# A two-layer Mamba and convolution kernel: GpSimd takes states in pairs, nine of sixteen states are turned, and all orders are laid out anew

## The chip, the cores and the metric

The kernel runs on one core of one Trainium2 chip. The metric is the device time of one execution in microseconds (us), as the median of several runs. The kernel before takes 832.44 us (three runs, 832.38 to 833.9).

The core's engines work side by side, each through its own list of instructions in order: TensorE (PE), VectorE (DVE), ScalarE (ACT), GpSimd (POOL), and SyncE (SP), which here only issues DMA transfers. They meet through semaphores. An instruction that waits holds back all that stands behind it on its engine.

## What is computed

An input x of 4 x 128 x 32 x 32 goes through two Mamba blocks whose outputs are added to x, and then through a residual block of two 3x3 convolutions with one-bit weights, batch norm and ReLU. Nearly all the time goes to the two Mamba blocks:

```python
xz = einsum('bld,ed->ble', x, W_in); xc, z = split(xz, 2, axis=-1)
xc = silu(causal_conv_of_4_taps(xc) + conv_b)
dbc = einsum('ble,re->blr', xc, W_x)              # 8 columns for dt, 16 for B, 16 for C
dt = softplus(einsum('blr,er->ble', dbc[..., :8], W_dt) + b_dt)
A = -exp(A_log)                                   # 256 channels x 16 states
def step(h, inp):
    dt_t, B_t, C_t, x_t = inp
    h = exp(dt_t[:, :, None] * A) * h + (dt_t * x_t)[:, :, None] * B_t[:, None, :]
    return (h, einsum('bdn,bn->bd', h, C_t))
y = (transpose(ys) + xc * D_skip) * silu(z)
out = einsum('ble,de->bld', y, W_out)
```

## The kernel before

The Mamba work is cut into 16 items k (4 images x 2 chunks of 512 tokens x 2 blocks). An item has 16 states; global state n = 16 k + s. Channels lie on partitions, 256 of them as two halves, so one state of one item is a tile of 128 x 1024. For each state four steps follow one another:

- a decay exp(dt A), two ACT activations (`plain_decays`, L713, L721; `turned_decays`, L724, L732),
- an input u B with u = dt xc. A *plain* state gets it from a POOL multiplication of u with a row of B spread over all partitions (`times_b`, L621, L634). A *turned* state gets it in the token layout: four ACT activations multiply `u_tok` with a column of `b_tok` (`products`, L742, L752), and eight PE transposes turn the result into PSUM (`turn_input`, L1149, L1158),
- the scan over the tokens, one DVE instruction (`scan`, L955, L967),
- the output, scan times a spread row of C, on POOL for the states of `POOL_C` (`times_c`, L637, L643), on DVE for the others (L970, L977). PE then adds the state up in PSUM (`sum_states`, L1168, L1165).

The buffers set the distance between these steps. `state` has `SLOTS` = 9 tiles; tile n is free when state n - 9 has been summed (`wait_slot_free`, L348). PSUM has two `pair` buffers of two banks; pair n % 2 holds the decay of a plain or the input of a turned state, and is free when state n - 2 has been scanned, or, where DVE makes the output, when that is made (`wait_pair_free`, L338). Three `product` buffers are free when the third state turned before has left them.

Beside the states of item k, item k + 1 is prepared (`prepare` on PE L1194, ACT L762, POOL L646): `project` (taps, L1126), xc, `project_z`, gate, dbc, dt, u, and the token copies `b_tok` and `u_tok`. ACT needs tables for that: one for silu, back to exp, one for softplus, back to exp, so four table loads an item (L768, L784, L791, L797). dbc is 40 rows x 512 columns; SP stores its 32 rows of B and C to DRAM (`store_rows`, L544) and spreads them over the partitions (`spread_b`, `spread_c`, L561 to L573), waiting in order for the readers of the item before. PE shares the banks `work[0]` and `work[1]` among taps, z, dbc, dt, the token copies and the output pieces.

The order on each engine comes from tables by slot s of 16 (L64 to L92: `PE_TURNS`, `PE_SUMS`, `POOL_B`, `ACT_DECAYS` and so on), and each engine walks the slots. On DVE the order is scan 0 to 15 with each output right behind its scan; `post` (gating, L980) stands behind scan 4, `add_output` (the result of two blocks onto the image, L994) behind slot 13. The last item has more turned states (`LAST_TURNED`, L100) and nearly all outputs on POOL. After it come the last gating, batch norm, and the convolutions.

The states of an item before: turned 1, 3, 6, 7, 10, 13, 14, 15; outputs on POOL 0, 1, 2, 3, 7, 8, 10, 12, 14, 15 (L54 to L58).

Of the kernel before, what the change touches and what calls it, by code (L numbers as in the profile page):

```python
# [44 lines left out]
SLOTS = 9  # L45
# [17 lines left out]

PE_TAPS = {13: ((2, 0),), 14: ((2, 1),), 1: ((1, 2), (1, 3)), 3: ((1, 4), (1, 5), (1, 6), (1, 7))}  # L64
PE_OUT = {8: (0,), 10: (1,)}
PE_LAST_OUT = 2
DVE_LAST_OUT = 4
PE_TURNS = {1: (3,), 4: (6,), 5: (7,), 8: (10,), 11: (13,), 12: (14,), 13: (15,), 15: (17,)}
PE_SUMS = {0: (-4, -3), 2: (-2,), 3: (-1,), 4: (0,), 6: (1, 2), 8: (3, 4), 9: (5,), 10: (6, 7), 11: (8,), 12: (9,),
           13: (10,), 15: (11,)}  # L70
POOL_B = {0: (4,), 1: (5,), 5: (8, 9), 8: (11, 12), 12: (16,), 13: (18,)}
ACT_DECAYS = {1: (2,), 3: (4,), 4: (5,), 7: (8,), 8: (9,), 9: (11,), 10: (12,), 15: (16,)}
ACT_TURNED = {2: (3, 6), 4: (7,), 8: (10,), 9: (13,), 13: (14,), 14: (15, 17)}
ACT_EARLY = {6: (13,), 13: (15,), 15: (17,)}
# [12 lines left out]
POOL_U = 8

LATE_SUMS = sum(e < 0 for states in PE_SUMS.values() for e in states)
DVE_POST = 4  # L90
DVE_OUT = 13

POST_INSIDE = True
AT_KERNELS = (12, 15)
ACT_RATES = 2
ACT_THIRD = 2
ACT_DIAGONAL = 3

LAST_DVE = (5, 15)
LAST_POST = 5  # L100
LAST_TURNED = tuple(sorted(TURNED + (4, 5, 9, 12)))
LAST_DECAYS = {1: (2, 3), 2: (4, 5), 3: (6,), 4: (7,), 6: (8, 9), 7: (10,), 9: (11, 12), 10: (13,), 12: (14,), 13: (15,)}
LAST_PRODUCTS = {0: (5,), 1: (6,), 3: (7,), 4: (9,), 5: (10,), 7: (12,), 8: (13,), 10: (14,), 12: (15,)}
# [11 lines left out]


def ahead(n):
    return LAST - NST + LAST_TURNED[2] if n == LAST - NST + TURNED[2] else n

# [17 lines left out]

def pool_outputs(n):
    m = min(n, LAST - NST)
    return before(POOL_C, m) + sum(s not in LAST_DVE for s in range(n - m))  # L140


def dve_outputs(n):
    return n - pool_outputs(n)
# [1279 lines left out]
```

## Time and profile before

| | before |
|---|---|
| median of 3 runs | 832.44 us (832.38 to 833.9) |
| span of the profiled execution | 828.0 us; the page gives no other time of that execution |
| busy PE / DVE / ACT / POOL | 757.3 / 747.6 / 728.6 / 706.3 us |
| granted TensorE clock, mean | 0.979 |

A row of the order of time gives start, duration, engine, line, operation, output and inputs, and in brackets the idle time before it with what ended it. Starts are from the beginning of the span. Neighbours on one engine can overlap a little, so what an instruction costs a full engine is read from start to start. PE records two entries for each float32 matmul.

### The profile page before, as it was taken

To read this page: it belongs to the slowest core of one execution; us is meant where nothing else is said; L and a number is where in the kernel's file an instruction comes from. 1 tells how busy PE (TensorE), PEld (TensorE's weight loads), DVE (VectorE), ACT (ScalarE), POOL (GpSimd) and SP (SyncE) were. 2 spreads that over 40 slices of the span, in tenths; PEclk is the share of its full clock that TensorE was granted. 3 is DMA by queue.
4 is the path that set the end of the run, shared out by engine and by line. 5 is a ranking of instruction groups with operands and counts; after the bars stand their busy time and mean duration, and the time that the engine had idled before them with its cause. 6 is when DMAs were issued, how large, how long until landed. Compare 5 with 4: busy or idle time off the path is not lost.

```text
span 828.0 us, 13175 instructions
## 1 busy us (share of the span) xinstructions
PE 757.3 (91%) x4542; PEld 380.7 (46%) x4542; DVE 747.6 (90%) x483; ACT 728.6 (88%) x1313; POOL 706.3 (85%) x333
## 2 busy tenths in 40 slices
PE   8888989898999999998989999999999897899998
PEld 5534333343344444444343444344444444547876
DVE  4899999999999999999999999999999999995141
ACT  5999999999999999999999999999999999965050
POOL 0669999999999999999999999999999999980000
PEclk9999999999999999999999999999999999999999
DMA  7826170726162433526170716252443526100011
GB/s 203 307 71 220 38 265 29 259 72 252 58 213 96 174 136 101 203 103 212 40 270 26 257 52 243 92 209 100 150 159 92 208 69 224 52 1 1 1 39 63
DMA packets 39146, 110.97 MB, mean 134 GB/s; under 512 B 7244, under 2 KB 9384, under 8 KB 39080
## 3 DMA queue, kind: packets, MB, share of 16 engines
q1 hardware_dynamic: 37724, 109.84, 38.1%
q8 instruction: 36, 0.59, 0.3%
q10 hardware_dynamic: 1356, 0.29, 0.2%
q14 instruction: 30, 0.25, 0.1%
HBM read 106.97 MB, written 3.15 MB: 133 GB/s over the span
## 4 chain that ended last, share of the span: by engine, by line
DVE 46%; issue 22%; PE 15%; ACT 14%; POOL 2%; DMA 1%; DVEq 0%; ACTq 0%; POOLq 0%
DVE state L967 21%; DVE bank L967 19%; PE bank L1394 8%; ACT product L752 4%; ACT bank L721 3%; ACT state L732 3%; PE bank L1165 2%; DVE state L977 2%; PE bank L1158 1%; ACT L791 1%; POOL state L634 1%; ACT dt L796 1%; PE bank L1144 1%; POOL state L643 1%; PE bank L1262 1%
## 5 line engine op out<-in xcount | busy, mean ns | idle before, releaser
L643 POOL TENSOR_TENSOR state<-state,wide 128x1024 f32<-128x1024 f32 x164 | 384.9, 2370 | 3.0 <-DVE state L967 2.9
L634 POOL TENSOR_TENSOR state<-u,wide 128x1024 f32<-128x1024 f32 x123 | 290.1, 2372 | 8.0 <-PE bank L1165 5.9
L1165 PE MATMUL bank<-state,ident 64*64 64x512 f32 x2048 | 264.7, 628 | 8.2 <-POOL state L643 8.1
L967 DVE TENSOR_TENSOR_SCAN state<-state,bank 128x1024 f32<-128x1024 f32 x100 | 225.5, 2268 | 0.3 <-PE bank L1158 0.3
L752 ACT ACTIVATE product<-u_tok,b_tok 128x256 f32<-128x256 f32 x528 | 219.1, 497 | 0.8 <-PE bank L1158 0.2
L1158 PE MATMUL bank<-ident,product 128*128 128x128 f32 x1056 | 143.7, 280 | 49.3 <-ACT product L752 26.1
L1158 PEld LDWEIGHTS bank<-ident,product 128*128 128x128 f32 x1056 | 115.2, 142 | 143.6 <-issue 83.7
L721 ACT ACTIVATE bank<-dt,a_neg 128x512 f32<-128x512 f32 x248 | 160.3, 677 | 19.7 <-DVE state L967 13.1
L732 ACT ACTIVATE state<-dt,a_neg 128x512 f32<-128x512 f32 x264 | 171.5, 710 | 0.0
L967 DVE TENSOR_TENSOR_SCAN state<-bank,state 128x1024 f32<-128x1024 f32 x64 | 145.2, 2269 | 1.0 <-ACT bank L721 1.0
L967 DVE TENSOR_TENSOR_SCAN bank<-bank,state 128x1024 f32<-128x1024 f32 x60 | 137.0, 2283 | 0.8
L1165 PEld LDWEIGHTS bank<-state,ident 64*64 64x64 f32 x2048 | 67.8, 137 | 123.6 <-issue 108.0
L1144 PE MATMUL bank<-x_t,w_tap 128*128 128x512 f32 x256 | 120.5, 603 | 0.2 <-DVE w_tap L519 0.2
L977 DVE TENSOR_TENSOR state<-bank,wide 128x1024 f32<-128x1024 f32 x92 | 112.5, 1223 | 8.4 <-DVE bank L967 0.5
L1144 PEld LDWEIGHTS bank<-x_t,w_tap 128*128 128x128 f32 x256 | 44.6, 188 | 63.3 <-issue 63.3
L967 DVE TENSOR_TENSOR_SCAN bank<-state,bank 128x1024 f32<-128x1024 f32 x32 | 72.9, 2278 | 0.5 <-PE bank L1158 0.5
L1394 PE MATMUL bank<-wide 128*128 128x512 f32 (+1 forms) x288 | 67.4, 395 | 2.4 <-ACT wide L871 1.4
L1394 PEld LDWEIGHTS bank<-wide 128*128 128x128 f32 x288 | 54.2, 189 | 15.7 <-issue 1.7
L657 POOL TENSOR_TENSOR u<-dt,xc 128x1024 f32<-128x1024 f32 x15 | 35.4, 2362 | 2.5 <-POOL state L634 2.5
L1219 PE MATMUL bank<-dbc,w_dt 8*128 8x512 f32 x64 | 31.7, 613 | 0.3 <-ACT dbc L686 0.3
L1209 PE MATMUL bank<-xc,w_x 128*40 128x512 f32 x64 | 30.6, 600 | 0.0
L1192 PE MATMUL bank<-x_t,w_z 128*128 128x512 f32 x64 | 30.2, 592 | 0.0
(99 smaller groups left out, 496.0 us busy)
## 6 DMA issues: line engine op xcount, KB each, us to landing
wide<-bc_rows SPq DMA_DIRECT2D x176, 512.0 KB, 6.2
wide<-bc_rows SPq DMA_DIRECT2D x32, 256.0 KB, 3.6
x_t<-in_x_dram SPq DMA_DIRECT2D x4, 512.0 KB, 4.8
out_dram<-x_t SPq DMA_DIRECT2D x8, 256.0 KB, 2.0
k_room<-in_L_conv_w_dram SPq DMA_DIRECT2D x2, 576.0 KB, 5.8
bc_rows<-dbc SPq DMA_DIRECT2D x16, 64.0 KB, 1.6
state<-in_L_conv_W_in_dram SPq DMA_DIRECT2D x2, 256.0 KB, 3.8
x_tok<-in_x_dram ACTq DMA_DIRECT2D x1, 256.0 KB, 3.6
```

The source lines that it names most:

```text
L634: pool.tensor_tensor(tile(n), u[:, :, :], over_halves(b_wide[:, PLAIN.index(s), :]), ALU.mult).then_inc(plain_input, 1)
L643: pool.tensor_tensor(tile(n), tile(n), over_halves(c_wide[:, n % NST, :]), ALU.mult).then_inc(output_pool, 1)
L657: pool.tensor_tensor(u[:, :, :], dt[m][:, :, :], xc[m][:, :, :], ALU.mult).then_inc(u_ready, 1)
L721: act.activation(pair[n % PAIRS][:, h, :], dt[k % 2][:, h, :], ACT.Exp, scale=a_neg[k % 2][:, h, s:s + 1]).then_inc(plain_decay, 1)
L732: act.activation(tile(n)[:, h, :], dt[k % 2][:, h, :], ACT.Exp, scale=a_neg[k % 2][:, h, s:s + 1]).then_inc(turned_decay, 1)
L752: act.activation(product[j % PRODUCTS][:, blk, :], u_tok[:, blk, :], ACT.Identity, scale=b_tok[k % 2][:, blk, s:s + 1]).then_inc(product_r ...
L967: dve.tensor_tensor_scan(flat(target), flat(decay), flat(source), 0.0, ALU.mult, ALU.add).then_inc(scanned, 1)
L977: dve.tensor_tensor(tile(n), pair[n % PAIRS], over_halves(c_wide[:, s, :]), ALU.mult).then_inc(output_dve, 1)
L1144: mm = pe.matmul(by_sequence(work[h]), w_tap[k % 2][:, h, tap, :], chunk_of(k, tap), start=(tap == 0), stop=(tap == KCONV - 1))
L1158: mm = pe.transpose(pair[n % PAIRS][:, h, 128 * blk:128 * blk + 128], product[j % PRODUCTS][:, blk, 128 * h:128 * h + 128], ident[:, :])
L1165: return pe.matmul(y_sum[64 * h:64 * h + 64, b, :], weights[rows, :], source[rows, h, :], start=first, stop=last)
L1394: mm = pe.matmul(by_row(bank[n])[:, dst, :], k_exact[layer][:, q, :], shifted(part, q)[:, src, 0:W], start=(q == TAP_ORDER[0] and part == ...
```

## The change

`state` gets a tenth slot. Nine states are turned (1, 3, 6, 7, 8, 9, 12, 14, 15). POOL makes eleven outputs, ten of them as five pairs (0,1), (2,3), (4,5), (9,10), (11,12), and 13 alone; DVE makes 6, 7, 8, 14, 15. Of the seven plain inputs POOL makes (4,5) and (10,11) as pairs, and 0, 2, 13 alone. A pair is one instruction over two slots; its semaphore counts once. In the last item outputs go one by one, and only inputs (4,5) are a pair.

dbc is made as two halves of 256 columns, on partitions 0 to 39 and 64 to 103, each by a matmul into 64 rows of PSUM; dt likewise from two row groups into two banks. SP stores two pieces of rows for one. W_dt is loaded twice per block, so that it lies on both row groups.

ACT loads three tables an item (silu, softplus, exp): products run while the silu table is in, and no plain decay stands between gate and dt. The slot tables are replaced by an order written out per engine. DVE's and POOL's whole orders are below, and ACT's; of PE's, the parts that the text uses. `sum` is `sum_states`, `turn` is `turn_input`.

```diff
-SLOTS = 9
+SLOTS = 10
-TURNED = (1, 3, 6, 7, 10, 13, 14, 15)
+TURNED = (1, 3, 6, 7, 8, 9, 12, 14, 15)
-POOL_C = (0, 1, 2, 3, 7, 8, 10, 12, 14, 15)
+POOL_C = (0, 1, 2, 3, 4, 5, 9, 10, 11, 12, 13)
-B_GROUPS = ((0,), (2,), (4, 5), (8, 9), (11, 12))
+B_GROUPS = ((0,), (2,), (4, 5), (10, 11), (13,))
+C_PAIRS = ((0, 1), (2, 3), (4, 5), (9, 10), (11, 12))
-LAST_TURNED = tuple(sorted(TURNED + (4, 5, 9, 12)))
+LAST_TURNED = tuple(sorted(TURNED + (10, 11, 13)))
 # store_rows (SP)
-                sp.dma_start(bc_rows[k % 2], dbc[0:BC, :]).then_inc(rows_stored, 16)
-                sp.wait_ge(rows_stored, 16 * (k + 1))
+                for a in range(2):
+                    sp.dma_start(bc_rows[k % 2][:, THALF * a:THALF * (a + 1)],
+                                 dbc[64 * a:64 * a + BC, :]).then_inc(rows_stored, 16)
+                sp.wait_ge(rows_stored, 32 * (k + 1))
 # POOL, times_b and times_c
-                pool.tensor_tensor(tile(n), u[:, :, :], over_halves(b_wide[:, PLAIN.index(s), :]),
+                for m in group:
+                    wait_slot_free(pool, m)
+                pool.tensor_tensor(tiles(group), u_for(len(group)), rows(b_wide, PLAIN.index(s), len(group)),
                                    ALU.mult).then_inc(plain_input, 1)
-                pool.tensor_tensor(tile(n), tile(n), over_halves(c_wide[:, n % NST, :]),
+                pool.tensor_tensor(tiles(group), tiles(group), rows(c_wide, group[0] % NST, len(group)),
                                    ALU.mult).then_inc(output_pool, 1)
 # POOL, the order of an item (n = 16 k); times_c(n) of a pair's second state makes both
+                times_b(n + 4)
+                times_c(n + 1)
+                times_c(n + 3)
+                times_c(n + 5)
+                times_b(n + 10)
+                times_b(n + 13)
+                make_u(k + 1)
+                times_b(n + NST)
+                times_c(n + 10)
+                times_c(n + 12)
+                times_c(n + 13)
+                times_b(n + NST + 2)
 # ACT, the order of an item (then = n + 16)
+                decays(n + 4)
+                decays(n + 5)
+                act.preload_act_table_set("silu_and_others")
+                make_xc(k + 1, 0)
+                products(n + 8)
+                make_xc(k + 1, 1)
+                gates(k + 1, 0)
+                products(n + 9)
+                products(n + 12)
+                gates(k + 1, 1)
+                copy_dbc(k + 1)
+                products(n + 14)
+                act.preload_act_table_set("softplus")
+                make_dt(k + 1)
+                act.preload_act_table_set("exp_and_others")
+                decays(n + 10)
+                decays(n + 12)
+                decays(n + 11)
+                copy_b_tok(k + 1)
+                products(n + 15)
+                decays(n + 14)
+                decays(n + 13)
+                copy_u_tok(k + 1, 0)
+                decays(n + 15)
+                copy_u_tok(k + 1, 1)
+                decays(then + 1)
+                products(then + 1)
+                products(then + 3)
+                decays(then + 3)
+                decays(then)
+                products(then + 6)
+                decays(then + 6)
+                decays(then + 7)
+                decays(then + 2)
+                decays(then + 8)
+                products(then + 7)
+                decays(then + 9)
 # DVE, the order of an item
+                scan 0, 1, post(k - 1, 0), 2, 3, post(k - 1, 1), 4, 5, 6, times_c 6, scan 7, 8,
+                times_c 7, 8, scan 9, 10, 11, 12, 13, 14, times_c 14, scan 15, add_output(k), times_c 15
 # PE, the order of an item
+                turn 3, taps 2, 3, 7 of item k + 1, sum 0, turn 6, project_z(k + 1, 0), sum 1, turn 7,
+                project_dbc(k + 1), project_z(k + 1, 1), turn 8, sum 2, 3, project_dt(k + 1), turn 9, sum 4,
+                turn_b(k + 1), sum 5, 6, 7, 8, turn 12, output_piece, turn_u(k + 1, 0), output_piece,
+                turn_u(k + 1, 1), turn 14, sum 9, taps 4, 5 of item k + 2, turn 15, sum 10, 11, 12, 13,
+                turn 17, sum 14, 15, taps 0, 1, 6 of item k + 2
 # PE, project_dbc and project_dt (before: one matmul of 512 columns per half of the channels)
+                        mm = pe.matmul(work[0][64 * a:64 * a + 64, 0:THALF], w_x[m][:, h, :],
+                                       xc[m][:, h, THALF * a:THALF * (a + 1)], start=(h == 0), stop=(h == HALVES - 1))
+                        mm = pe.matmul(work[a][:, THALF * h:THALF * (h + 1)], w_dt[k % 2][rows, 128 * h:128 * h + 128],
+                                       dbc[rows, :])
```

Before the first item's slots ACT now also makes decays 2, 3, 6, 7, 8, 9 and products 3, 6, 7, and only then decays 4 and 5.

## Rows read from the trace of the kernel before

**Rows 1.** The page's first part: busy time of each engine over the span

```profile
PE 757.3 (91%) x4542; PEld 380.7 (46%) x4542; DVE 747.6 (90%) x483; ACT 728.6 (88%) x1313; POOL 706.3 (85%) x333
```

**Rows 2.** Stretches of one item: PE, PEld, DVE, ACT, POOL busy, granted clock, DMA

```profile
287.63:332.11 44.48, 41.98 (x260) 19.22 (x256) 43.54 (x26) 42.87 (x79) 44.25 (x21) 0.96 0.40 137
...
376.55:421.00 44.45, 40.77 (x256) 18.84 (x256) 43.87 (x26) 43.12 (x80) 44.22 (x21) 1.00 0.40 141
```

**Rows 3.** Order of time, POOL: start us, duration us, instruction

```profile
344.38 4.68 POOL L643 TENSOR_TENSOR state<-state,wide 128x1024 f32<-128x1024 f32 x2
349.02 2.35 POOL L634 TENSOR_TENSOR state<-u,wide 128x1024 f32<-128x1024 f32 x1
```

**Rows 4.** Groups on POOL, whole span: count | busy us, mean ns | idle before

```profile
L643 POOL TENSOR_TENSOR state<-state,wide 128x1024 f32<-128x1024 f32 x164 | 384.9, 2370 | 3.0 <-DVE state L967 2.9
...
L657 POOL TENSOR_TENSOR u<-dt,xc 128x1024 f32<-128x1024 f32 x15 | 35.4, 2362 | 2.5 <-POOL state L634 2.5
...
L671 POOL MEMSET wide<- 128x512 f32 x1 | 0.5, 525 | 0.0
...
L1413 POOL MEMSET const-float32-1.0<- 128x1 f32 x1 | 0.1, 99 | 0.0
```

**Rows 5.** Order of time, DVE, inside one item

```profile
355.28 1.21 DVE L977 TENSOR_TENSOR state<-bank,wide 128x1024 f32<-128x1024 f32 x1
356.41 2.29 DVE L967 TENSOR_TENSOR_SCAN bank<-bank,state 128x1024 f32<-128x1024 f32 x1
358.80 1.23 DVE L977 TENSOR_TENSOR state<-bank,wide 128x1024 f32<-128x1024 f32 x1
...
383.28 4.46 DVE L967 TENSOR_TENSOR_SCAN state<-state,bank 128x1024 f32<-128x1024 f32 x2
```

**Rows 6.** Order of time, ACT, inside one item

```profile
342.43 3.29 ACT L752 ACTIVATE product<-u_tok,b_tok 128x256 f32<-128x256 f32 x8
345.62 1.28 ACT L721 ACTIVATE bank<-dt,a_neg 128x512 f32<-128x512 f32 x2
...
349.90 1.30 ACT L721 ACTIVATE bank<-dt,a_neg 128x512 f32<-128x512 f32 x2 [0.51 <-DVE state L967]
...
355.31 1.28 ACT L768 ACT_TABLE_LOAD   x1
...
364.89 0.57 ACT L686 ACTIVATE dbc<-bank 40x512 f32<-40x512 f32 x1
```

**Rows 7.** Groups on ACT in one item, 376.55 to 421.0: the plain decays

```profile
L721 ACT ACTIVATE bank<-dt,a_neg 128x512 f32<-128x512 f32 x16 | 10.3, 676 | 1.2 <-DVE state L967 0.9 <-DVE state L977 0.3
```

**Rows 8.** Order of time, PE: two sums at the lower clock, then an item's dbc

```profile
324.90 3.28 PE L1165 MATMUL bank<-state,ident 64*64 64x512 f32 x16
...
362.25 1.91 PE L1209 MATMUL bank<-xc,w_x 128*40 128x512 f32 x4
364.09 1.95 PE L1165 MATMUL bank<-state,ident 64*64 64x512 f32 x16
...
368.07 1.06 PE L1158 MATMUL bank<-ident,product 128*128 128x128 f32 x8
```

**Rows 9.** Order of time, first item (ACT, DVE) and last item (DVE)

```profile
27.82 1.71 ACT L752 ACTIVATE product<-u_tok,b_tok 128x256 f32<-128x256 f32 x4
...
42.43 2.28 DVE L967 TENSOR_TENSOR_SCAN bank<-bank,state 128x1024 f32<-128x1024 f32 x1
...
76.93 2.27 DVE L967 TENSOR_TENSOR_SCAN state<-bank,state 128x1024 f32<-128x1024 f32 x1
...
698.89 2.26 DVE L967 TENSOR_TENSOR_SCAN state<-bank,state 128x1024 f32<-128x1024 f32 x1
...
704.32 2.29 DVE L967 TENSOR_TENSOR_SCAN state<-bank,state 128x1024 f32<-128x1024 f32 x1 [0.98 <-ACT bank L721]
```

**Rows 10.** The page's sixth part: transfers, KB each, median us to landing

```profile
wide<-bc_rows SPq DMA_DIRECT2D x32, 256.0 KB, 3.6
...
bc_rows<-dbc SPq DMA_DIRECT2D x16, 64.0 KB, 1.6
```

More of the change, by code:

```diff
@@ L135, in by_pool, with c_group, b_group, plain_inputs @@
     return n % NST in POOL_C if n < LAST - NST else n % NST not in LAST_DVE
+def c_group(n):
+    pairs = C_PAIRS if n < LAST - NST else LAST_PAIRS
+    return next((tuple(n - n % NST + s for s in p) for p in pairs if n % NST in p), (n,))
+def b_group(n):
+    group = next(q for q in B_GROUPS if n % NST in q)
+    return tuple(m for m in (n - n % NST + s for s in group) if not is_turned(m))
 def pool_outputs(n):
-    m = min(n, LAST - NST)
-    return before(POOL_C, m) + sum(s not in LAST_DVE for s in range(n - m))
+    return sum(by_pool(m) and c_group(m)[0] == m for m in range(n))
+def plain_inputs(n):
+    return sum(not is_turned(m) and b_group(m)[0] == m for m in range(n))
 def dve_outputs(n):
-    return n - pool_outputs(n)
+    return sum(not by_pool(m) for m in range(n))
 def mamba_conv_kernel(nc, t, out):
@@ new lines, in gates, with make_xc, copy_dbc @@
+                wait(act, z_mm, 2 * k + h + 1)
+                act.activation(gate[k % 2][:, h, :], z_place(k)[h], ACT.Silu).then_inc(gate_ready, 1)
+            def make_xc(k, h):
+                wait(act, u_ready, k - 1)
+                wait(act, taps_mm, 2 * k + h + 1)
+                if k == 0:
+                    act.wait_ge(*copied(4))
+                act.activation(xc[k % 2][:, h, :], work[h], ACT.Silu, bias=conv_b[k % 2][:, h:h + 1]).then_inc(xc_ready, 1)
+            def copy_dbc(k):
+                wait(act, dbc_mm, 2 * k + 2)
+                wait(act, rows_stored, 32 * k)
+                copy(dbc[:, :], work[0][:, 0:THALF]).then_inc(dbc_ready, 1)
@@ L850, in _ @@
+            for s in range(NST):
+                for e in LAST_DECAYS.get(s, ()):
+                    decays(LAST - NST + e)
+                for e in LAST_PRODUCTS.get(s, ()):
+                    products(LAST - NST + e)
+            wait(act, plain_input, plain_inputs(LAST))
             for n in range(2):
@@ L890, in _ @@
             dve.memset(least[:, :], -A_LEAST).then_inc(zeros, 1)
+            for m in range(2):
+                dve.memset(w_x[m][:, :, XROWS:], 0.0).then_inc(zeros, 1)
             def scale_taps(m):
@@ new lines, in project_dt @@
+            def project_dt(k):
+                wait(pe, dbc_ready, k + 1)
+                if k == 0:
+                    pe.wait_ge(*copied(6))
+                for h in range(HALVES):
+                    for a in range(2):
+                        if h == 0 and a == 1:
+                            wait(pe, gate_ready, 2 * k + 2)
+                        rows = slice(64 * a + BC, 64 * a + XROWS)
+                        mm = pe.matmul(work[a][:, THALF * h:THALF * (h + 1)], w_dt[k % 2][rows, 128 * h:128 * h + 128],
+                                       dbc[rows, :])
+                        if h == HALVES - 1:
+                            mm.then_inc(dt_mm, 1)
@@ new lines, in turn_b @@
+            def turn_b(k):
+                wait(pe, dt_ready, HALVES * (k + 1))
+                for blk in range(BLOCKS):
+                    rows = slice(blk // 2 * 64, blk // 2 * 64 + BC)
+                    if k == 0 and blk == 2:
+                        pe.wait_ge(b_tok_mm, 1)
+                    mm = pe.transpose(b_tok_place(k)[:, blk // 2, blk % 2 * BC:blk % 2 * BC + BC],
+                                      dbc[rows, blk % 2 * 128:blk % 2 * 128 + 128], ident[rows, rows])
+                    if blk % 2 == 1:
+                        mm.then_inc(b_tok_mm, 1)
@@ new lines, in _ @@
+            project_dbc(0)
+            for g in GROUPS_AT_DBC:
+                transposes(g)
+            project_dt(0)
+            turn_b(0)
+            pe.wait_ge(k_summed, 2)
+            pe.matmul(work[0][:, 128:130], ones[:, :], k_abs[:, :])
+            for g in GROUPS_AT_B_TOK:
+                transposes(g)
+            turn_u(0, 0)
+            turn_u(0, 1)
+            for g in GROUPS_AT_U_TOK:
+                transposes(g)
+            pe.wait_ge(*copied(EARLY_GROUPS - 1))
+            for g in GROUPS_AHEAD:
+                transposes(g)
```

590 lines of the change are left out of this document (290 added, 300 removed).

## The prediction

> **What bounds the kernel now.** I read the page's first part, then the busy time period by period, then the order of time engine by engine. [rows 1] is an average over unlike stages; [rows 2] is the stage that matters. There an item takes 44.45 us, and in it POOL is busy 44.2, DVE 43.5 to 43.9, ACT 42.9 to 43.1, PE 40.8 to 42.0 us. So all four are nearly full, and two are full. POOL starts a new instruction every 2.32 us ([rows 3]: two from 344.38, the next at 349.02). DVE idles only the 0.1 us between a scan and the product that reads it [rows 5]: by starts, a scan behind a scan costs 2.19 (4.46 for two, the second lasting 2.27), a scan with its own product next 2.39, a product 1.13. ACT waits 1.2 us an item, always before a plain decay [rows 7], at most 0.51 at once [rows 6], for the pair buffer that DVE frees; its work is 44.45 - 1.2 = 43.2. Fourteen periods, 76.93 to 698.89, are 622 of the 828 us [rows 9]; before them lie setup and a slower first item, behind them the last item and the convolution, 129.1. So I work out one period and multiply by 14.
>
> **POOL.** Before: 10 outputs, 8 inputs, u: 19 tiles, 19 x 2.32 = 44.1, and 0.37 for memset and waits. After: 11 outputs, 7 inputs, u: 19 tiles again, in 12 instructions, of which 7 take two tiles (five outputs, two inputs). So POOL gains only the fixed part d of an instruction, seven times. No two-input operation of another size is in the trace. The least d: the operand patterns get a level more; an instruction with a repeated operand takes 2.370 us, u without one 2.362 [rows 4], 0.01 per repeated operand, so d may be -0.03. The most: a memset of one element takes 0.10, of 512 0.53 [rows 4], that is 0.8 ns per element and 0.10 fixed; two inputs may cost a little more, I say 0.15. Some of it hides already, since durations of 2.37 start 2.32 apart. I take d = 0.10 as the nearest row: POOL needs 44.45 - 7 x 0.10 = 43.75 (43.4 to 44.66).
> The Trainium skill (GPSIMD Engine Reference, section 3.1) gives 4497 ns for an addition of this kind on 2048 elements; an estimate from it is d = 2 x 2.32 - (4.50 - 0.05) = 0.19 and POOL at 43.1. No row here shows it.
>
> **DVE.** Five outputs of its own (6, 7, 8, 14, 15) for six: -1.13. Of the six, five stand right behind their scan; of the five, two do (6 and 14), since 7 goes behind scan 8 and 15 behind the image addition: 3 x 0.2 = -0.6. So 44.45 - 1.75 = 42.7.
>
> **ACT.** One state more is turned: its decay costs the same two activations, its four products are new, 1.60 ([rows 6]: eight between 342.43 and 345.62). One table load less, -1.28. The dbc copy on 256 columns for 512: 0.57 before [rows 6], between half and all of it, I take 0.37: -0.2. Split xc and gate pairs cost 0.1 at most, dt has as many elements. ACT's work becomes 43.2 + 1.6 - 1.3 - 0.2 = 43.3. It has 1.2 us of waits now and room for some 0.45 after; that is the thin place.
>
> **PE.** One more turn, +1.0. dbc and dt fill halves of the array that work together: half of 1.84 saved at each (dbc: 362.25 to 364.09), -1.8, if they overlap as the quarters of a sum do (eight records in 0.97, where dbc's four take 1.84) [rows 8]; if not, +0. It idles 2.5 us and more in the period, so this is no term, but its order matters: what is queued behind a wait there is late.
>
> **SP and memory.** Two stores of rows for one, one issue more (0.3 us), landing 1.6, then a one-row load of 3.6 [rows 10]. In the order below dbc is copied at 19.7, so B of state 0 is there by 25.7; POOL wants it at 29. One state fewer is loaded. Two more small loads on ACT's queue at the start end before its first wait. Nothing on the path.
>
> **One period, laid by hand**, clock from the start of scan 0, DVE at the intervals above: scans 3, 4, 5, 6, 9, 10, 15 at 7.1, 9.9, 12.1, 14.3, 24.5, 26.7, 39.0; outputs 6, 7, 8 at 16.7, 22.2, 23.3; next scan 0 at 42.7. POOL starts inputs (4,5) at p, outputs (0,1) at p + 4.5, (2,3) p + 9.1, (4,5) p + 13.6, inputs (10,11) p + 18.2, u p + 25.1, input 0 p + 27.6, outputs (9,10) p + 29.9 to p + 34.4, 13 until p + 41.3. POOL never waits if outputs (4,5) find scan 5 done (14.4), so if p is above 0.9. DVE is held by POOL where PE's order is sum 9, two taps, turn 15: p + 34.4 + 0.97 + 1.84 + 1.0 + 0.3 of handing on = p + 38.5, when scan 15 can start. DVE's spare, 43.75 - 42.7 = 1.05, is used up there when p is 1.5. So the period settles with POOL full, 0.6 from its own first wait. ACT: plain decay 5 waits for scan 3 (9.4); from there decay 5, table, xc, gate, four sets of products (8, 9, 12, 14), dbc, two tables, dt and decay 10 add up to 16.7, done at 26.2; scan 10 wants it at 26.7. Turn 9 starts when output 7 is done (23.4) and ends at 24.7, 0.2 late, inside DVE's spare. POOL is the longest; I add 0.05 for such holds: **43.8 us** a period.
>
> **Ends.** First item: decays 7, 8, 9 and 7's products (5.3 us) come ahead of plain decay 4 on ACT. Before, it was done in time for scan 4 at 42.43; by ACT's new order from its first products (27.82) it ends at 44.2, and decay 10 at 62.2 with DVE ready for scan 10 at 61.1 [rows 9]. Against 1.75 of DVE work saved I get +1.5 (0 to +2.5). Last item: DVE held 0.98 for decay 2 (704.32) and less for two turns [rows 9]. Decay 2 is now issued earlier, and two inputs on POOL are one instruction at the start. I take -1.3 (-1.8 to 0). Tail unchanged.
>
> **Sum.** 14 x (43.8 - 44.45) = -9.1; +1.5; -1.3: -8.9. The profiled span of 828.0 becomes 819.1. The page gives no time beside its span; the median of the runs, 832.44, is 4.4 above it, so 832.44 - 8.9 = **823.5**.
>
> **Rivals.** *A pair sheds more than 0.15.* Then POOL falls under ACT's 43.3; period 43.4 by ACT: 14 x -1.05 + 0.2 = -14.5, 818. For it: an operation with two inputs has more to set up than a memset. Against: the 0.05 that is hidden already. By the Trainium skill's figure above this is the case.
> *The pair sheds nothing*, and the change does not do what it says on the engine that is full: period 44.45, DVE held for POOL, 832.44 + 0.2 = 832.6. For it: part of the fixed cost is hidden back to back, perhaps all.
> *ACT's waits grow (slower).* Seven plain decays wait for a pair buffer; six of them (5, 10, 11, 13, next 0 and 2) stand on my clock less than 1.3 us from the scan or output that frees it, where now three wait. At 0.4 each, the mean now (1.2 for three), 43.3 + 2.4 = 45.7, 14 x 1.25 + 0.2: 850. It decides from 44.45 - 43.3 = 1.15 us of waits an item; at 1.7 it is 840. For it: ACT gets the most work and has the least spare. Against: on the clock only decay 5 really waits (0.6), and an ACT that is late finds its buffers free.
> An aggravation of any case: the granted clock is 0.96 in one period and 1.00 in another, 0.03 apart in length [rows 2]: a stretch at 1.2 GHz among 2.4, right behind dt, where two sums take 3.28 instead of 1.95 [rows 8]. PE's spare swallows these 1.3 now; in front of turn 15 it would not.
>
> **How the numbers follow.** Forecast 0.50 (819 to 829: period 43.5 to 44.2), more from the pair 0.20 (815 to 819), nothing from it 0.10 (831 to 834), ACT's waits 0.20 (835 to 850). Faster and slower mean by more than 0.2% (1.7 us), what a measurement here can tell from no change: faster 0.70, same 0.10, slower 0.20. The range 815 to 840 takes in the least d (period 44.7, 836) and half of the last case.
>
> **What would show it.** Right: pairs on POOL 4.5 to 4.6 us start to start, u every 43.8, POOL with no wait but the one before u; scan 15 waiting about 1 us for turn 15; three tables an item; ACT waiting under 0.6. Wrong: pairs at 4.64 or more; POOL waiting before outputs (2,3) or (4,5), which means that DVE came late, and then who held it: a decay, so ACT; or turn 6, 9 or 15 with PE idle before it, so an order that waits for POOL too early.

## The result, and the profile after

The changed kernel takes 827.79 us (median of 7 runs, 827.01 to 831.0) against 832.44 (829.56 to 834.68, 7 runs): a ratio of 0.9957, 95% interval 0.9939 to 0.9975. It is faster, as forecast and inside the range, but by 0.43% and not by 1.1%. The profiled execution's own time is 827.01, the fastest of the seven, with a span of 825.2, so 1.8 us lie around the span; the span before was 828.0. One execution of 860.98 us (below, the first item's order on ACT) and two of the kernel before fell into a slower state with a lower granted clock and are left out of ranges and ratios.

First the page's first part, to be read against [rows 1]: PE, DVE, ACT and POOL are each busy for less time, only PE's weight loads take longer. PE issues 248 instructions more, for the ninth turn and for dbc and dt in halves, and POOL 106 fewer, for the pairs.

```profile
PE 742.3 (90%) x4790; PEld 397.9 (48%) x4790; DVE 730.6 (89%) x472; ACT 726.1 (88%) x1358; POOL 693.2 (84%) x227
```

The span was cut at three scans on DVE: scan 0 of items 0, 1 and 15. The starts of after, in the order of time:

```profile
26.19 2.29 DVE L1024 TENSOR_TENSOR_SCAN state<-bank,state 128x1024 f32<-128x1024 f32 x1
...
78.93 2.28 DVE L1024 TENSOR_TENSOR_SCAN state<-bank,state 128x1024 f32<-128x1024 f32 x1
...
692.81 2.28 DVE L1024 TENSOR_TENSOR_SCAN state<-bank,state 128x1024 f32<-128x1024 f32 x1
```

| stage | before [rows 9] | after | difference | forecast |
|---|---|---|---|---|
| to scan 0 of item 1 | 76.93 | 78.93 | +2.0 | +1.5 |
| 14 periods | 621.96 (44.43 each) | 613.88 (43.85 each) | -8.1 | -9.1 |
| from scan 0 of item 15 to the end | 129.1 | 132.4 | +3.3 | -1.3 |
| span | 828.0 | 825.2 | -2.8 | -8.9 |

So the period, which carried the forecast, is right to 0.05 us, and the last item gives back what the sum counted as a gain. Two periods of after, by engine (us, then busy time of PE, PEld, DVE, ACT, POOL, granted clock, DMA), to be read against [rows 2]:

```profile
298.42:342.01 43.59, 39.42 (x276) 19.73 (x272) 42.48 (x25) 42.94 (x83) 43.36 (x14) 1.00 0.42 141
342.01:386.01 44.00, 40.83 (x276) 20.55 (x272) 42.48 (x25) 42.82 (x81) 43.34 (x14) 0.96 0.45 152
```

POOL is still the full engine. But there are now two lengths, and the longer one has the lower clock. Before, the same two clocks lay 0.03 us apart [rows 2]. POOL's order of time, answering [rows 3]:

```profile
347.92 13.55 POOL L657 TENSOR_TENSOR state<-state,wide 128x2048 f32<-128x2048 f32 x3
361.40 6.88 POOL L646 TENSOR_TENSOR state<-u,wide 128x2048 f32<-128x2048 f32 x2
368.44 2.36 POOL L668 TENSOR_TENSOR u<-dt,xc 128x1024 f32<-128x1024 f32 x1 [0.17 <-POOL state L646]
...
371.45 2.37 POOL L646 TENSOR_TENSOR state<-u,wide 128x1024 f32<-128x1024 f32 x1 [0.43 <-PE bank L1252]
```

Three pairs take 361.40 - 347.92 = 13.48, so 4.49 each where two singles took 4.64: a pair sheds 0.15. Then POOL, which is the bound, waits 0.43 us for a sum. PE's order of time shows why, first in the shorter period, then in the longer one:

```profile
321.95 1.06 PE L1245 MATMUL bank<-ident,product 128*128 128x128 f32 x8 [1.34 <-DVE state L1034]
322.95 1.09 PE L1252 MATMUL bank<-state,ident 64*64 64x512 f32 x8
...
365.54 1.94 PE L1245 MATMUL bank<-ident,product 128*128 128x128 f32 x8 [1.34 <-DVE state L1034]
367.41 1.71 PE L1252 MATMUL bank<-state,ident 64*64 64x512 f32 x8
```

Both times PE stands 1.34 us before turn 9, for DVE's output 7. In the second the turn takes 1.94 for 1.06 and sum 4 behind it 1.71 for 1.09: the granted clock is 0.55 from 365.5 to 369.1 and 1.00 from 321.9 to 324.1, so most of the slow stretch runs at 1.2 GHz and the other at 2.4. Sums 5 and 6 stand behind these, and input 0 of the next item needs the slot that sum 6 frees. Ten of the fourteen periods are of the longer kind (43.9 to 44.14). DVE is held too, 1.07 us for 0.19 in the shorter period:

```profile
367.59 2.29 DVE L1024 TENSOR_TENSOR_SCAN state<-state,bank 128x1024 f32<-128x1024 f32 x1 [1.07 <-PE bank L1245]
```

That hold is used up later: scan 15 waits 0.71 us for PE in the shorter period and still 0.25 (at 382.36) in the longer one, so DVE is early there both times.

```profile
338.36 2.30 DVE L1024 TENSOR_TENSOR_SCAN bank<-state,bank 128x1024 f32<-128x1024 f32 x1 [0.71 <-PE bank L1245]
```

The last item of after, on DVE, with its last scan:

```profile
702.61 2.29 DVE L1024 TENSOR_TENSOR_SCAN state<-bank,state 128x1024 f32<-128x1024 f32 x1 [0.80 <-ACT bank L743]
...
714.19 4.46 DVE L1024 TENSOR_TENSOR_SCAN state<-state,bank 128x1024 f32<-128x1024 f32 x2 [1.96 <-ACT state L754]
719.89 2.29 DVE L1024 TENSOR_TENSOR_SCAN state<-state,bank 128x1024 f32<-128x1024 f32 x1 [1.24 <-PE bank L1245]
...
736.15 2.28 DVE L1024 TENSOR_TENSOR_SCAN bank<-state,bank 128x1024 f32<-128x1024 f32 x1
```

The last scan of the kernel before:

```profile
738.88 2.28 DVE L967 TENSOR_TENSOR_SCAN bank<-state,bank 128x1024 f32<-128x1024 f32 x1
```

From its scan 0 to its last scan the last item takes 43.34 us (692.81 to 736.15), before 39.99 (698.89 to 738.88): the 3.3 us of the table lie here. The last item of after, on ACT:

```profile
712.78 1.34 ACT L754 ACTIVATE state<-dt,a_neg 128x512 f32<-128x512 f32 x2 [3.97 <-PE bank L1252]
```

And on PE:

```profile
705.04 1.94 PE L1245 MATMUL bank<-ident,product 128*128 128x128 f32 x8 [4.68 <-DVE state L1024]
708.96 1.99 PE L1252 MATMUL bank<-xc,d_diag 64*64 64x512 f32 x8 [1.98 <-DVE k_room L1045]
710.72 1.93 PE L1252 MATMUL bank<-state,ident 64*64 64x512 f32 x8
712.58 1.50 PE L1245 MATMUL bank<-ident,product 128*128 128x128 f32 x8
```

Read from the bottom: turn 7 (712.58) stands behind sum 0 (710.72), sum 0 behind the start of the sum (708.96), and that waits for the gating of item 14 on DVE, which stands behind scan 5, as it did before the change. Decay 10 takes the slot of state 0, so ACT waits 3.97 us for sum 0. Scan 7, for which the row names a decay, starts when turn 7 ends (712.58 + 1.50 = 714.08). From 708.96 PE works through its list without a pause. Scan 9's later wait of 1.24 is for turn 9, which stands there behind turn 8, two sums and an output piece, while its products had been ready since 708.8. PE's granted clock over these 43.34 us is 0.88; over the 39.99 before it was 0.96.

### The profile page after: what moved, and what is told of

Its sections match the earlier page's. It is cut to its first block, busy times and chain, and to the rows that moved or that the text cites. A ratio compares the mean times of both kernels' runs of the same rounds, so it can differ in the third digit from the quotient of the medians.

```text
span 825.2 us, 13613 instructions
## 1 busy us (share of the span) xinstructions
PE 742.3 (90%) x4790; PEld 397.9 (48%) x4790; DVE 730.6 (89%) x472; ACT 726.1 (88%) x1358; POOL 693.2 (84%) x227
## 4 chain that ended last, share of the span: by engine, by line
PE 26%; DVE 23%; issue 20%; ACT 18%; POOL 12%; DMA 1%; DVEq 0%; POOLq 0%; ACTq 0%; SPq 0%
DVE state L1024 12%; PE bank L1252 8%; POOL state L657 8%; PE bank L1532 8%; DVE bank L1024 6%; ACT product L774 6%; ACT state L754 5%; PE bank L1245 4%; PE bank L1231 3%; ACT bank L743 3%; POOL state L646 3%; DVE state L1034 2%; DVE x_tok L1045 1%; DVE k_room L1045 1%; POOL u L668 1%
## 5 line engine op out<-in xcount | busy, mean ns | idle before, releaser
L657 POOL TENSOR_TENSOR state<-state,wide 128x2048 f32<-128x2048 f32 (+1 forms) x104 | 407.0, 3946 | 13.9 <-DVE state L1024 13.9
L646 POOL TENSOR_TENSOR state<-u,wide 128x1024 f32<-128x1024 f32 (+1 forms) x77 | 248.6, 3250 | 6.6 <-PE bank L1252 4.3
L774 ACT ACTIVATE product<-u_tok,b_tok 128x256 f32<-128x256 f32 x588 | 246.7, 500 | 2.0 <-PE bank L1245 1.8
L1024 DVE TENSOR_TENSOR_SCAN state<-bank,state 128x1024 f32<-128x1024 f32 x108 | 242.9, 2272 | 0.9 <-ACT bank L743 0.8
L754 ACT ACTIVATE state<-dt,a_neg 128x512 f32<-128x512 f32 x294 | 192.9, 711 | 5.1 <-PE bank L1252 5.1
L1024 DVE TENSOR_TENSOR_SCAN bank<-state,bank 128x1024 f32<-128x1024 f32 x76 | 171.8, 2278 | 5.2 <-PE bank L1245 5.2
L1024 DVE TENSOR_TENSOR_SCAN state<-state,bank 128x1024 f32<-128x1024 f32 x71 | 161.2, 2273 | 14.7 <-PE bank L1245 12.6
L1034 DVE TENSOR_TENSOR state<-bank,wide 128x1024 f32<-128x1024 f32 x77 | 92.4, 1217 | 3.6
L1333 PE MATMUL bank<-ident,u 128*128 128x128 f32 x128 | 20.4, 286 | 9.6 <-ACT u_tok L708 9.6
L789 ACT ACTIVATE xc<-bank,vectors 128x512 f32<-128x512 f32 x32 | 21.7, 679 | 0.9 <-PE bank L1231 0.7
```

What stands on the lines that cost most here:

```text
L646: pool.tensor_tensor(tiles(group), u_for(len(group)), rows(b_wide, PLAIN.index(s), len(group)), ALU.mult).then_inc(plain_input, 1)
L657: pool.tensor_tensor(tiles(group), tiles(group), rows(c_wide, group[0] % NST, len(group)), ALU.mult).then_inc(output_pool, 1)
L754: act.activation(tile(n)[:, h, :], dt[k % 2][:, h, :], ACT.Exp, scale=a_neg[k % 2][:, h, s:s + 1]).then_inc(turned_decay, 1)
L774: act.activation(product[j % PRODUCTS][:, blk, :], u_tok[:, blk, :], ACT.Identity, scale=b_tok[k % 2][:, blk, s:s + 1]).then_inc(product_r ...
L1024: dve.tensor_tensor_scan(flat(target), flat(decay), flat(source), 0.0, ALU.mult, ALU.add).then_inc(scanned, 1)
L1034: dve.tensor_tensor(tile(n), pair[n % PAIRS], over_halves(c_wide[:, s, :]), ALU.mult).then_inc(output_dve, 1)
```

## The experiments

All start from the changed kernel, and every ratio is to the kernel before on the same chip; the runs used three chips, so medians of different runs are compared only roughly. The diffs are shortened.

**Earlier gating in the last item.** Where does the last item lose?

```diff
-                if s == LAST_POST:
-                    post(ITEMS - 2, 0)
-                    post(ITEMS - 2, 1)
+                if s in (1, 3):
+                    post(ITEMS - 2, s // 2)
-LAST_SUMS = {4: (0,), ...
+LAST_SUMS = {3: (0,), ...
```

> Edit of the changed kernel, in the last item alone: the gating of the item before in halves behind scans 1 and 3 instead of both behind scan 5, and sum 0 ahead of turn 6 on PE. Theory order: with the tenth slot decay 10 of the last item needs sum 0, sum 0 needs the gating, and the gating stands behind scan 5, so ACT's queue waits 4.0 us and turn 7 stands behind sum 0. Then ACT's wait of 3.97 before decay 10 goes, the last item (scan 0 to the statistics behind its last output, 692.81 to 739.67, 46.9 us) falls to 42.5 to 44, the span from 825.2 to 821 to 823. Theory clock: the last item is long because PE runs 10 us at the lower clock from 703; the low stretch comes from the 4.7 us in which PE waits for scan 4, which this edit fills only in part; then the item stays above 45.5 and the span above 824.

Measured: 824.62 us (823.55 to 827.85), ratio 0.9903 (0.9879 to 0.9928). ACT's order of time in the last item, where decay 10 is at 712.10:

```profile
710.49 1.71 ACT L774 ACTIVATE product<-u_tok,b_tok 128x256 f32<-128x256 f32 x4 [2.10 <-PE bank L1244]
712.10 1.32 ACT L754 ACTIVATE state<-dt,a_neg 128x512 f32<-128x512 f32 x2
```

The wait of 3.97 is gone; item 15 starts 3.05 us later in this execution (695.86), the slowest of the six, yet decay 10 comes earlier. From scan 0 of item 15 to the end it is 826.1 - 695.86 = 130.2, and to the last scan 41.13 (43.34 in after), so 2.2 of the 3.3 us are explained by this queue. That is less than the 2.9 to 4.4 that the theory expected: the other theory, the lower clock, has a part too. Turn 7 waits again and runs slowly, and the item's granted clock is 0.92:

```profile
712.27 1.90 PE L1244 MATMUL bank<-ident,product 128*128 128x128 f32 x8 [1.90 <-ACT product L774]
```

The first item, which this edit does not touch, lasts 54.9 us here and 52.7 in after: it differs by 2 us between executions.

**The square from PSUM.** In the first item DVE's small square (128x2) took 3.69 us, and everything behind it came late:

```profile
29.50 3.69 DVE L970 TENSOR_TENSOR k_mean_sq<-k_mean 128x2 f32<-128x2 f32 x1
...
41.08 1.29 DVE L526 COPY x_t<-bank 128x512 f32<-128x512 f32 x2 [1.11 <-PE bank L1195]
...
45.84 4.46 DVE L1024 TENSOR_TENSOR_SCAN state<-bank,state 128x1024 f32<-128x1024 f32 x2
```

Scan 4, the last row, waits for nothing then. The square ends at 33.19; the two instructions that POOL has beside it from 26.34, an input and the pair (4,5), end at 33.17. The edit lets it read one input from PSUM, and PE waits for the square too before it uses that bank again:

```diff
-dve.tensor_tensor(k_mean_sq, k_mean, k_mean, ALU.mult)
+dve.tensor_scalar(k_mean_sq, work[0][:, 128:130], k_mean[:, 0:1], 1.0 / WCOUNT, ALU.mult, ALU.mult)
```

> Edit: in the first item the square of the kernel's mean is made by DVE from PSUM and one scalar, not from two SBUF tiles; nothing else. Theory shared port: the 128x2 product took 3.69 us (1.25 before) because DVE with two inputs in SBUF waits for the end of POOL's instruction, which now is a pair of 4.5 us; then it takes under 0.3 us, the copies behind it come 3.3 earlier, PE's wait of 4.36 before the transposes shrinks by as much, and scan 0 of the second item starts at 75.5 to 76.5 instead of 78.93; the span falls by 2 to 3.5. Theory ACT, the forecast's: the first item is held by the decays moved ahead on ACT; then decay 4 or 10 becomes what scan 4 or 10 waits for, and the second item starts no earlier than 78.

Measured: 828.28 us (826.98 to 831.45), ratio 0.9956 (0.9937 to 0.9974): no change, as the second theory expected. DVE:

```profile
30.04 0.22 DVE L970 TENSOR_SCALAR k_mean_sq<-bank,k_mean 128x2 f32<-128x2 f32 x1
...
45.03 4.47 DVE L1025 TENSOR_TENSOR_SCAN state<-bank,state 128x1024 f32<-128x1024 f32 x2 [2.08 <-ACT bank L743]
```

The square falls to 0.22, and scan 4 then waits 2.08 for decay 4. That is the forecast's own mechanism (decay 4 done by 44.2, 1.8 after scan 4's start before), which the square had hidden: two causes, one behind the other. The first item of this trace is no shorter, 54.7 us.

**Sum 4 ahead of turn 9.** A sum that is ready goes into PE's wait.

```diff
-                turn_input(n + 9)
                 sum_states(n + 4)
+                turn_input(n + 9)
```

> Edit: on PE sum 4 stands ahead of turn 9 instead of behind it, in each of the first 15 items; nothing else. In the changed kernel PE idles 1.3 us before turn 9 and in ten of fourteen periods is then at 1.2 GHz for a stretch; in those POOL waits 0.3 to 0.55 before the next item's input 0 (slot of state 6, freed by sum 6) and the period is 43.93 to 44.17; in the four without it 43.55 to 43.57. Theory clock and order: with sum 4 in the gap sum 6 is done about 1 us earlier whether the clock falls or not; POOL no longer waits before input 0, all periods 43.5 to 43.65, span 821 to 823. Rival: what costs is the late turn 9, which holds scan 9 by 1.07 and so the end of the item; turn 9 is no earlier here, and the mean period stays above 43.8.

**A product with weights of zero ahead of turn 9.** PE gets more to do, the order stays. (The edit also makes the tile of zeros, by one memset.)

```diff
+                for b, h in QUARTERS:
+                    sum_quarter(b, h, zero_w[:, :], xc[k % 2], False, False)
                 turn_input(n + 9)
```

> Edit: in each of the first 15 items PE makes one more set of four quarter matmuls with zero weights (it adds nothing) right ahead of turn 9, in the gap where it idles 1.3 us; order and results otherwise as in the changed kernel. Theory clock: PE stays busy there, the granted clock stays at 2.4 GHz in those stretches (mean 0.969 rises above 0.985), turn 9 and sum 4 take 1.0 each and not 1.9 and 1.7, POOL's wait before input 0 goes, periods 43.5 to 43.65, span 821 to 823. Theory order: the low clock has another cause or does no harm, sum 6 is as late as before or later, and the mean period stays at 43.8 or above.

Measured: sum 4 first 826.52 us (823.82 to 827.36), ratio 0.9918 (0.9896 to 0.994); zero weights 825.31 us (823.79 to 827.56), ratio 0.991 (0.9888 to 0.9931). Stretch 300 to 681 us of after, columns as above:

```profile
300.00:681.00 381.00, 350.65 (x2362) 173.55 (x2355) 369.52 (x209) 373.03 (x702) 376.07 (x113) 0.97 0.40 140
```

The same stretch with sum 4 first:

```profile
300.00:681.00 381.00, 345.95 (x2386) 172.71 (x2381) 371.94 (x211) 375.15 (x708) 378.95 (x115) 1.00 0.41 143
```

And with zero weights:

```profile
300.00:681.00 381.00, 354.61 (x2456) 175.04 (x2454) 372.39 (x210) 375.17 (x707) 378.94 (x115) 1.00 0.42 143
```

Both bring the granted clock from 0.97 to 1.00 and POOL from 376.1 to 378.9 us busy of 381. PE's order of time with zero weights, at the place of the wait:

```profile
364.88 1.09 PE L1254 MATMUL bank<-xc,zero_w 64*64 64x512 f32 x8
366.29 1.06 PE L1247 MATMUL bank<-ident,product 128*128 128x128 f32 x8 [0.32 <-DVE state L1036]
```

With zero weights PE works 4 us more than in after, and the kernel is faster all the same: it was not PE's work that cost, but its clock behind the wait. In both runs scan 9's wait falls to 0.19 too, so they do not part the late sum from the late turn; that POOL, the bound, waits for a sum, and that scan 15 had time left, speaks for the sum. POOL's inputs in the same stretch of after, by group (busy us, mean ns, idle before and its releaser):

```profile
L646 POOL TENSOR_TENSOR state<-u,wide 128x1024 f32<-128x1024 f32 (+1 forms) x44 | 142.6, 3261 | 2.9 <-PE bank L1252 2.9
```

With zero weights:

```profile
L647 POOL TENSOR_TENSOR state<-u,wide 128x1024 f32<-128x1024 f32 (+1 forms) x45 | 144.9, 3239 | 0.0
```

The 2.9 us that POOL waited for sums in these 8.7 periods are gone, and nearly every period there is 43.55 to 43.6. This is POOL's floor. The first periods stay at 44.0, and over the whole span the granted clock is 0.977 and 0.981. The span with zero weights is the expected one (823.0, expected 821 to 823), with sum 4 first it is not (824.5): its first item lasted 55.3 us.

**Singles for pairs.** Is POOL's fixed part really what the change gains?

```diff
-C_PAIRS = ((0, 1), (2, 3), (4, 5), (9, 10), (11, 12))
+C_PAIRS = ()
-                times_c(n + 1)
-                times_c(n + 3)
-                times_c(n + 5)
+                for s in range(6):
+                    times_c(n + s)
```

(and likewise for 9 to 13)

> The changed kernel, but POOL makes every output by an instruction of its own; orders, buffers and turned states stay. Theory (POOL is full and the pair is what the change gains): five pairs less at 0.14 to 0.15 us each (4.50 start to start against 2 x 2.32) put 0.7 us into each period, so 43.85 becomes 44.55 and the time 827.8 + 14 x 0.7 = 838 us (836 to 839), slower than before the change. Rival (the period of the changed kernel is set by PE at turn 9 and by the 0.3 to 0.55 us that POOL then waits before input 0): those waits swallow the longer work, and each state's output comes free earlier: 830 us or less, period 44.0. Second rival (the fixed part of an instruction hides back to back): no difference, 828.

Measured: 833.05 us (831.63 to 836.01), ratio 1.0007 (0.9991 to 1.0022): without the five pairs the change gains nothing. POOL:

```profile
395.47 13.97 POOL L657 TENSOR_TENSOR state<-state,wide 128x1024 f32<-128x1024 f32 x6
409.38 6.86 POOL L646 TENSOR_TENSOR state<-u,wide 128x2048 f32<-128x2048 f32 x2
416.41 2.36 POOL L668 TENSOR_TENSOR u<-dt,xc 128x1024 f32<-128x1024 f32 x1 [0.17 <-POOL state L646]
```

Six singles take 13.91, three pairs 13.48: 0.14 a pair. From u to u it is 44.27 (372.14 to 416.41), and POOL waits for no other engine in it. That is the floor of 43.57 and 5 x 0.14. The expected 838 was 5 too high, mostly since it added 0.7 to 43.85, in which POOL waits 0.3 for PE: singles use up that wait. So theory and first rival each hold in part, and of the pairs' 0.7 us a period after got only 0.4.

**A fourth table load.** How near is ACT?

```diff
                 copy_dbc(k + 1)
+                act.preload_act_table_set("exp_and_others")
                 products(n + 14)
```

> The changed kernel with a fourth table load put back into each item, to the exponential table between the dbc copy and state 14's products (1.28 us on ACT). Theory (ACT is next to full: in a period of 43.85 us it waits 1.0, so its work is 42.85 and becomes 44.13): period 44.15, 827.8 + 14 x 0.3 = 832 us (830 to 834). Rival (it stands in the path from dbc over dt to decay 10, and DVE waits for decay 10): the spare of DVE, 1.05, is gone by it and ACT's waits do not help: period 44.6 to 45.1, 838 to 846 us. Second rival (hidden in ACT's waits and in PE's): 828 us.

Measured: 836.37 us (835.43 to 837.98), ratio 1.005 (1.0034 to 1.0066). One period:

```profile
359.98:404.24 44.26, 40.94 (x280) 20.00 (x276) 42.72 (x25) 44.14 (x83) 43.40 (x14) 0.96 0.39 139
```

ACT is busy 44.14 of 44.26, and POOL idles 0.86. The expected period of 44.15 is met to 0.1, and 44.14 - 1.28 is about 42.85, ACT's work in after; the 4 us by which the time exceeds 832 are the first item and the second, where the load costs more (scan 0 of item 1 is at 82.79, of item 2 at 128.09, against 78.93 and 122.92 in after).

**The first item's order on ACT.** The square from PSUM, and in the first item decays 4 and 5 earlier, products 12 and 14 behind decay 10.

```diff
 # ahead of the loop
                 decays(7)
+                decays(4)
                 decays(8)
                 products(7)
+                decays(5)
 # in the loop
+                if k > 0:                # decays 4 and 5 likewise
+                    products(n + 12)     # for k = 0 behind decays(n + 10)
                 gates(k + 1, 1)
                 copy_dbc(k + 1)
+                if k > 0:
+                    products(n + 14)     # for k = 0 behind decays(n + 11)
```

> The changed kernel with two edits that act in the first item alone: DVE's small square reads PSUM for one input, and ACT makes decay 4 behind decay 7, decay 5 behind state 7's products, and states 12's and 14's products behind decay 10. Theory (two causes stand one behind the other in the first item: the square held until POOL's pair is done, and ACT's new order; taking away the first alone gave nothing since DVE then waited 2.08 us for decay 4): the first item falls from 52.7 us to 50 to 51, scan 4 waits for nothing, and the time is 827.8 - 2 to - 2.7 = 825.1 to 825.8 us. Rival (a later stage gives it back: POOL is full and DVE's gain is swallowed by the waits for sum 4 in the second item): first item shorter, second longer, 827.5 us. Second rival (the first item's length is set by POOL's pairs): no shorter item, 828 us.

Measured: 832.32 us (829.34 to 835.57), ratio 0.9988 (0.9969 to 1.0007), slower than after by 4.5 us in the median and 2.6 by the ratios: against every theory. Its other stages are those of after (periods of 43.84, last item 43.35). ACT:

```profile
55.88 0.60 ACT L781 ACTIVATE gate<-bank 128x512 f32<-128x512 f32 x1 [2.19 <-PE bank L1288]
...
59.73 1.27 ACT L804 ACTIVATE dt<-bank,vectors 128x512 f32<-128x512 f32 x2 [1.68 <-PE bank L1316]
```

PE:

```profile
49.02 1.19 PE L1288 MATMUL bank<-x_t,w_z 128*128 128x512 f32 x2 [3.20 <-ACT xc L789]
50.15 1.99 PE L1262 MATMUL bank<-state,ident 64*64 64x512 f32 x8
52.06 1.71 PE L1255 MATMUL bank<-ident,product 128*128 128x128 f32 x8
```

Scan 4 no longer waits, but turn 7 (52.06) stands behind z's projection, which waits for xc; PE idles 3.2 us and the turn takes 1.71 for 1.09, in part at 1.2 GHz. On ACT the moved products had filled the times that gate and dt need on PE: 2.19 + 1.68 = 3.87 us are now idle, and the item grows from 52.7 to 57.5, more than the 2 us by which it differs between executions. ACT has work without a pause from 27 us to the end of that item in after, but for 1.13 us; what it idles more, 2.7 us, is added. The rest of the 4.8 no row accounts for. That explanation is argued from these rows; the next kernels test whether the order costs, but not which of its two moves.

**All together**, first with that order on ACT:

> All edits together: gating halves of item 14 behind scans 1 and 3 of the last item and its sum 0 earlier, sum 4 ahead of turn 9, the square from PSUM, and the first item's order on ACT. Theory (the three stages add up, since they lie behind one another): last item -2.2 us, 14 periods 43.6 for 43.85, so -3.5, first item -2 to -2.7: 827.8 - 8.2 = 819.6 us (818 to 821.5). Rival (they swallow one another: the low clock moves on to another wait, and a shorter first item only lets POOL wait later): 823.5 to 825 us, no better than the best single one, 824.6.

Measured: 825.73 us (822.93 to 828.0), ratio 0.9912 (0.9889 to 0.9935): near the rival's number (823.5 to 825), but not for its reason. The first item is again long, 57.9 us (scan 0 of item 1 at 84.34), the periods are 43.5.

Then without it, that is gating, sum 4 and the square:

> Three edits together, without the first item's order on ACT: the gating of item 14 behind scans 1 and 3 and sum 0 earlier, sum 4 ahead of turn 9, the square from PSUM. Theory (the first item is bound by ACT, which has work without a pause from 27 us to the end of the item; the order tried for it only left ACT waiting 3.9 us for PE, so taking it back gives these back): first item 52.5 to 55 us instead of 57.9, the other stages as with that order (14 periods of 43.5 to 43.6, last item 41.1): a span of 818.5 to 820.5, a time of 820 to 822.5 us. Rival (the first item's length is only handed on, and POOL's first full item takes it back): 825 us as with that order.

Measured: 821.27 us (819.74 to 823.06), ratio 0.9854 (0.9831 to 0.9876), a span of 817.9. The first item is 52.4 us: the 4.5 come back when ACT's order does. The last item shows what the earlier gating had left over. Its list is the same in the gating run, with all edits together, and here, yet from scan 0 to the last scan it took 41.13, 41.13 and 39.90 us. The stretch in the gating run, then here, and turn 7 here:

```profile
695.86:736.99 41.13, 36.07 (x280) 22.75 (x284) 38.45 (x24) 33.26 (x66) 37.65 (x16) 0.92 0.12 43
...
688.93:728.83 39.90, 34.85 (x280) 21.15 (x284) 38.27 (x25) 33.15 (x66) 37.66 (x16) 0.96 0.11 43
...
705.32 1.06 PE L1245 MATMUL bank<-ident,product 128*128 128x128 f32 x8 [1.71 <-DVE state L1035]
```

In both, turn 7 starts 16.4 us behind scan 0; it takes 1.90 us there and 1.06 here, and turn 8 follows 1.2 us later there. So the last item lost 2.2 us to the queue behind the gating and 1.2 to the lower clock, together about the 3.3 of the table. Why the clock differs between these executions no row shows.

Without the square's edit:

> As the last, without the edit of the square: gating and sum 4 alone. Theory (the square's wait lies beside ACT's full first item and costs nothing): the same time as with it, within 1 us, 820 to 822.5. Rival (the square's 3.5 us do count once the later stages are free): 2 to 3 us more, 823 to 825.

Measured: 821.25 us (820.74 to 823.46), ratio 0.9861 (0.984 to 0.9883). The square's 3.5 us cost nothing that the time shows. With its edit scan 4 waits 3.08 us for decay 4 instead (in the run above), so they lie beside ACT's full item.

The three edits, and output 5 of the last item on POOL (`LAST_DVE = (15,)`), so that turn 7 finds its pair buffer free behind scan 5:

> The three edits, and in the last item POOL makes output 5 too. Theory (in the last item turn 7 waits for the pair buffer until DVE has made output 5, 1.2 us behind scan 5, and products 9 and 10 and decays 10 and 11 hang on it): the last item is 0.5 to 1.2 us shorter, 40.0 to 40.6, and the time 0.5 to 1.2 us below that of the three edits. Rival (POOL comes late by the 2.3 us that it gets more, and its sums hold the slots for decays 11 and 12 instead): 0 to 1 us longer.

Measured: 819.98 us (818.34 to 821.97), ratio 0.9838 (0.9813 to 0.9864). Scan 0 of item 15 to the last scan:

```profile
691.97 2.28 DVE L1025 TENSOR_TENSOR_SCAN state<-bank,state 128x1024 f32<-128x1024 f32 x1
...
730.52 2.28 DVE L1025 TENSOR_TENSOR_SCAN bank<-state,bank 128x1024 f32<-128x1024 f32 x1
```

38.55 us, where the three edits alone needed 39.9 and after 43.34. Turn 7 starts 15.1 us behind scan 0 for 16.4, and it now waits for scan 5 itself and no longer for output 5:

```profile
707.03 1.06 PE L1245 MATMUL bank<-ident,product 128*128 128x128 f32 x8 [1.64 <-DVE state L1025]
```

The granted clock of the stretch is higher too, 1.00 for 0.96, but the slow work of the other run lies ahead of turn 7's wait of 1.71. The time is 1.3 below the three edits; the spread of either is larger, so the item's length is the better witness. This kernel beats the kernel before and the changed one: 1.6% under the kernel before.

## Why the prediction was right in direction and wrong in size

- **What bounds, POOL:** right. POOL is full before and after; without pairs the gain is gone.
- **The size of d:** mis-sized. 0.10 was taken, 0.13 to 0.15 is measured (busy time falls by 0.89 a period for seven pairs; 0.15 by starts), at the upper edge of the bounds. The Trainium skill (GPSIMD Engine Reference, section 3.1) has 4497 ns for 2048 elements, from which 0.19 was estimated; the rows show 4.54 for one and 4.49 from start to start, so its figure fits the distance, and the overlap of 0.05 that was taken off it was already in it.
- **The period:** 43.8 forecast, 43.85 measured, but by two errors that cancel. POOL's own floor is 43.57, 0.2 lower by d. The clock takes 0.28 back: the prediction had the aggravation, priced its wait at 1.3 us, and looked for it at turn 15; it came at turn 9, whose 0.2 us of lateness had been put "inside DVE's spare". Missing was the next step: who stands behind turn 9 on PE. It was sum 6, and POOL's input 0 behind that. That the period came out right is luck.
- **ACT:** its work is 42.85 and not 43.3, and its waits did not grow. Of plain decays the page has 9.7 us of idle time for the whole span, before twice as much (19.7). The main rival's point of decision was right: with 1.28 us more (the fourth table load) ACT has no wait left and sets the period.

```profile
L743 ACT ACTIVATE bank<-dt,a_neg 128x512 f32<-128x512 f32 x218 | 140.9, 678 | 9.7 <-DVE state L1024 8.5
```

- **DVE and PE:** the spare was used up where it was expected (scan 15 waits 0.71 at 338.36), and dbc's eight records overlap: 1.08 for 1.9 [rows 8].

```profile
358.25 1.08 PE L1291 MATMUL bank<-xc,w_x 128*64 128x256 f32 x8
```

- **First item:** +2.0 for +1.5, inside its bounds, but by luck: in this trace scan 4 waits for nothing on ACT, since DVE, held by the square, comes to it only at 45.84, when decay 4 is done (43.71; 44.2 was worked out). And the item's length differs by 2 us between executions.
- **Last item:** this is the step that failed, by 4.6 of the 6.1 us that the span is off: the term "I take -1.3" measured +3.3. It was costed by two waits that go (decay 2; they did go, scan 2 waits for nothing) and not by the list of the new last item: decay 10 in the slot of state 0, sum 0 behind a gating that stands behind scan 5, turn 7 behind that sum. Each of these lines was in the text of the kernel. In its place the runs showed 2.2 us lost to this queue (the earlier gating gives them back) and 1.2 to the lower clock behind PE's waits (41.13 or 39.9 us for the same list). Output 5 on POOL takes another 1.3 off the item; at 38.55 it is then 1.4 shorter than before, about the gain that had been counted.
- **From span to median:** 4.4 us were put around the span; 1.8 lie there. The other 2.6 are the distance of the profiled execution (829.8 with its 1.8) from its median. So the median fell by 4.65 and the span by 2.8; the forecast of 823.5 is 4.3 too low, and not 6.1, by this chance. Where the usual execution of the kernel before spends the difference no row shows.

## What to carry to other kernels

Cost the first and the last pass of a loop by their own lists, instruction by instruction: the fourteen periods were worth 8 us here, and the last pass took 3 back, 2.2 of them by one gating in the wrong place. In a list that is worked off in order, ask of each waiting instruction not only whether its engine has spare time, but who stands behind it and whom those serve. Work that seems to be in the way may be what fills a wait: move it only after the row behind it shows no wait that it covered.

## What the runs showed of the hardware

- A DVE product of 128x2 with both inputs in SBUF took 3.69 us, until POOL's pair was done, and 0.22 with one input in PSUM. The Trainium skill (SBUF — State Buffer, section "Who interferes with whom") says that a DVE instruction with two SBUF inputs contends with a GpSimd instruction that reads SBUF, and calls the ports that the two share an exclusive lock. The rows agree: the product ended at 33.19, POOL's pair at 33.17. In the trace of the kernel before the same product took 1.25 us and ended at 31.17, with POOL's instruction beside it at 31.16. That instruction was a single, of 2.3 us; the pair is of 4.5.
- Of two equal waits of 1.34 us before turn 9, one was followed by work at 2.4 GHz and one by work at 1.2. A product with weights of zero, 1.09 us of work that changes nothing, cut the wait to 0.32, and the granted clock was 1.00 over the whole stretch from 300 to 681 us, for 0.97 without it. In the last item the same turn 7, at the same place of the same list, took 1.90 us behind a wait of 1.90 and 1.06 behind one of 1.71.
